# Statistics asked for later, small products moved into a projection, a table loaded ahead and a reordered last tile, in an attention and ternary feed-forward kernel

**Trace summary.** One profiled execution on the slowest core, in us unless ns is written; L12 is line 12 of the kernel. 1 busy time (PEld: TensorE's weight loads), 2 busy tenths in 40 slices (PEclk: granted clock), 3 DMA queues, 4 the chain that ended last, 5 costly groups with the idle time before them and its releaser, 6 DMA issues.

```text
span 2598.4 us, 41240 instructions; the slowest of 8 cores (2595.0 to 2598.4 us)
## 1 busy us (share of the span) xinstructions
PE 2550.4 (98%) x12486; PEld 1170.4 (45%) x12486; DVE 1663.4 (64%) x2284; ACT 1257.9 (48%) x1811; POOL 81.6 (3%) x123
## 2 busy tenths in 40 slices
PE   5999999999999999999999999999999999999998
PEld 2444444444444444444444444444444444444443
DVE  2554456777777775657657667667667657657544
ACT  2355554544444453653653653653653653653542
POOL 1000000000000000000000000000000000000000
PEclk8999999999999999999999999999999999999999
DMA  9555544554555412324324324424423423423322
GB/s 180 139 186 178 172 153 128 161 147 142 142 158 155 137 55 82 105 94 141 123 94 140 124 94 138 126 94 133 132 92 132 134 88 129 141 87 127 112 87 93
DMA packets 108421, 329.98 MB, mean 127 GB/s; under 512 B 8626, under 2 KB 25266, under 8 KB 100018
## 3 DMA queue, kind: packets, MB, share of 16 engines
q1 hardware_dynamic: 80706, 235.06, 28.5%
q0 software_dynamic: 27504, 92.28, 13.0%
HBM read 272.78 MB, written 65.01 MB: 130 GB/s over the span
## 4 chain that ended last, share of the span: by engine, by line
PE 95%; DMA 1%; DVE 1%; issue 1%; ACT 1%; POOL 0%; DVEq 0%; ACTq 0%; POOLq 0%
PE pb L595 29%; PE pv L564 13%; PE pb L522 9%; PE psm L564 8%; PE pb L459 8%; PE stsq L564 8%; PE pb L494 8%; PE pb L470 8%; DMA prep<-wk_n 1%; PE pv L509 1%; PE pv L481 1%; PE pb L424 1%; DVE ff L972 0%; DVE ffold L982 0%; ACT acc L834 0%
## 5 line engine op out<-in xcount | busy, mean ns | idle before, releaser
L595 PE MATMUL pb<-hop,wur 128*128 128x512 bf16 x3584 | 788.4, 379 | 1.2 <-DVE acc L1220 1.0
L595 PEld LDWEIGHTS pb<-hop,wur 128*128 128x128 fp8e4 x3584 | 350.4, 98 | 425.3 <-issue 6.8
L564 PE MATMUL pv<-xop,wur 128*128 128x512 f16 x1536 | 386.2, 379 | 1.0 <-DVE t L1159 0.2
L564 PE MATMUL psm<-xop,wur 128*128 128x512 f16 x1024 | 262.6, 379 | 1.3 <-ACT t L874 1.1
L564 PE MATMUL stsq<-xop,wur 128*128 128x512 f16 x1024 | 262.8, 379 | 0.0
L494 PE MATMUL pb<-xns,wgs 128*128 128x512 bf16 x1024 | 240.3, 380 | 0.0
L564 PEld LDWEIGHTS pv<-xop,wur 128*128 128x128 fp8e4 x1536 | 146.3, 97 | 188.9 <-issue 20.9
L522 PE MATMUL pb<-qs,wos 128*128 128x512 bf16 x1024 | 226.3, 379 | 0.2 <-DVE qs L1116 0.2
L459 PE MATMUL pb<-xns,wa 128*128 128x512 bf16 x1024 | 223.6, 379 | 1.8 <-ACT wa L731 0.9
L470 PE MATMUL pb<-wvs,xns 128*128 128x512 bf16 x1024 | 223.6, 379 | 0.0
L1182 DVE TENSOR_TENSOR hop<-hop,h 128x512 bf16<-128x512 bf16 x128 | 54.5, 426 | 220.0 <-ACT h L817 220.0
(11 more groups left out here) (132 smaller groups left out, 2914.0 us busy)
## 6 DMA issues: line engine op xcount, KB each, us to landing
wur<-wq SPq DMA_DIRECT2D x256, 448.0 KB, 3.6
stg<-wu_t SPq DMA_DIRECT2D x64, 1024.0 KB, 5.5
xf<-x_t SPq DMA_DIRECT2D x64, 512.0 KB, 4.7
out_t<-acc POOLq DMA_DIRECT2D x31, 1024.0 KB, 6.6
xmid<-xmo SPq DMA_DIRECT2D x16, 1024.0 KB, 9.8
xr<-xmid POOLq DMA_DIRECT2D x32, 512.0 KB, 6.6
wq<-wt POOLq DMA_DIRECT2D x32, 448.0 KB, 5.7
xb<-xmid POOLq DMA_DIRECT2D x7, 2048.0 KB, 20.8
```

Source lines behind the costliest of these rows:

```text
L564: mm = e.matmul(bank[:], w[:, OP[P], kc, :], xop[:, OP[P], kc, :], start=(P in (1, 2, 5) and kc == 0), stop=(kc == 3), skip_group_check=True)
L595: mm = e.matmul(bank[:], wur[unit_2(q, k // 4) % RING][:, OP[P], k % 4, :], hop[:, k, OP[P], :], start=(P in (1, 2, 5) and k == 0), stop=( ...
```

**Old kernel.**

| | before |
|---|---|
| median of 3 runs, us | 2601.13 |
| span of the profiled execution, slowest core, us | 2598.4 |
| TensorE busy, us (share) | 2550.4 (98%) |
| VectorE busy, us (share) | 1663.4 (64%) |
| ScalarE busy, us (share) | 1257.9 (48%) |
| mean granted TensorE clock, 8 cores | 0.996 to 0.998 |
| one 512-column product of L595, mean ns | 379 |
| one add of a finished output tile (L1220), mean ns | 688 |

**Computes.**

```python
x = x + attn(layernorm(x))        # Q,K,V,gate = x@W.T; chunks of 32 tokens
#   S = (Qc @ Kc.T) * decay**(i-j) (causal), O = S @ Vc
#   attn(x) = (sigmoid(x@W_g.T) * O) @ W_o.T + x
x = x + ffn(layernorm(x))
#   W -> ternary: clip(round(W / mean|W|), -1, 1)
#   ffn(x) = gelu(x@W1t.T + b1) @ W2t.T + b2      (1024 -> 4096 -> 1024)
```

**Modification.** In attention tile 14, `fstats(0, 0)` stands after the scores instead of before them, and `fstats(0, 1)` after tile 5 of the output projection instead of after tile 3 of the gate; VectorE's folds for it are spread over the gate multiplies, and ScalarE's `means(0, 1)` comes after the attention statistics of tile 15. In later blocks `fstats(b + 1, 0)` follows `f2(1, q + 2)` instead of preceding it. The two threshold products of tile 5 stand inside its output projection. ScalarE evaluates one Gelu on a scratch element after the last attention tile. In the last output tile product 6 comes before 2, product 7 before 3, and product 4 is made in two halves of 256 columns, the second in another bank; the four last stores become five and go out from SyncE's queue instead of GpSimd's.

```diff
@@ sync
+            for k, (s_e, d, t) in enumerate(((s_e11, 3, 0), (s_e22, 7, 1), (s_e12, 7, 0))):
+                e.wait_ge(s_e, q + 1)
+                e.dma_start(bass.AP(out_t, d * 128 * T + b * BLK + t * SUB, [[T, 128], [1, SUB]]),
+                            acc[:, d, t * SUB:(t + 1) * SUB]).then_inc(s_outq[k], 16)
+            for h in (0, 1):
+                e.wait_ge(s_eend, h + 1)
+                e.dma_start(bass.AP(out_t, 3 * 128 * T + b * BLK + SUB + 256 * h, [[T, 128], [1, 256]]),
+                            acc[:, 3, SUB + 256 * h:SUB + 256 * h + 256]).then_inc(s_outq[3 + h], 16)
...
@@ tensor, attention tile
                     mm.then_inc(s_v, 1)
-                if i == nsub - 2:
-                    fstats(0, 0)
...
                 mm.then_inc(s_S, 1)
+                if i == nsub - 2:
+                    fstats(0, 0)
...
-                    if do == 3 and i == nsub - 2:
-                        fstats(0, 1)
...
                     mm.then_inc(s_wop, 1)
-                if i == THETA_SUB:
-                    e.wait_ge(s_theta, 1)
-                    e.wait_ge(s_cen, i + 2)
-                    e.matmul(psm[0:1, 0:NUNIT], onecol[:], pcol[:], start=True, stop=True).then_inc(s_misc, 1)
-                    e.wait_ge(s_theta, 3)
-                    e.matmul(psm[:, 0:2], ones1f[:], thr[:], start=True, stop=True).then_inc(s_misc, 1)
-                    e.wait_ge(s_theta, 4)
+                    if i == THETA_SUB and do == 3:
+                        e.wait_ge(s_theta, 1)
+                        e.wait_ge(s_cen, i + 2)
+                        e.matmul(psm[0:1, 0:NUNIT], onecol[:], pcol[:], start=True, stop=True).then_inc(s_misc, 1)
+                    if i == THETA_SUB and do == 6:
+                        e.wait_ge(s_theta, 3)
+                        e.matmul(psm[:, 0:2], ones1f[:], thr[:], start=True, stop=True).then_inc(s_misc, 1)
+                    if i == nsub - 2 and do == 5:
+                        fstats(0, 1)
@@ tensor, feed-forward block
                     for m in (2, 3):
+                        f2(1, q + m)
                         if p == 0 and b + 1 < nblk and m == 2:
                             fstats(b + 1, 0)
-                        f2(1, q + m)
+                        if b == nblk - 1 and p == 1 and m == 3:
+                            break
                         f2(7, q + m - 1)
...
-            tail[0](7, tail[1])
-            tail[0](4, tail[1])
+            q = nblk * 8 - 1
+            f2(7, q - 1)
+            f2(5, q)
+            f2(6, q)
+            f2(2, q)
+            f2(4, q - 1)
+            f2(7, q)
+            f2(3, q)
+            for h in (0, 1):
+                e.wait_ge((s_e22, s_e11)[h], q + 1)
+                bank = (ga[q % 2][:, 0:256], gb[:, 256:512])[h]
+                for k in range(8):
+                    mm = e.matmul(bank, wur[unit_2(q, k // 4) % RING][:, OP[4], k % 4, :],
+                                  hop[:, k, OP[4], 256 * h:256 * h + 256],
+                                  start=(h == 1 and k == 0), stop=(k == 7), skip_group_check=True)
+                mm.then_inc(s_qend, 1)
@@ scalar
-                    if do == 3 and last2:
-                        means(0, 1)
...
                 if last2:
+                    means(0, 1)
                     rows_rstd(0)
+
+            e.wait_ge(s_const, 80)
+            e.activation(thr[0:1, 0:1], ldec[:], AF.Gelu, bias=0.0, scale=1.0).then_inc(s_pre, 1)
@@ vector, attention tile
-                    fvar(0, 0)
                 e.wait_ge(s_S, i + 1)
...
                 if last2:
-                    fchunks(0, 1, 0)
+                    fvar(0, 0)
+                    fold_a(0, 1, 0, 0)
...
                     if last2 and dc == 0:
-                        fchunks(0, 1, 1)
+                        fold_a(0, 1, 0, 1)
+                    if last2 and dc == 1:
+                        fold_b(0, 1, 0)
                     if last2 and dc == 2:
-                        fvar(0, 1)
+                        fold_c(0, 1, 0)
+                        fold_a(0, 1, 1, 0)
+                    if last2 and dc == 3:
+                        fold_a(0, 1, 1, 1)
+                    if last2 and dc == 4:
+                        fold_b(0, 1, 1)
+                    if last2 and dc == 5:
+                        fold_c(0, 1, 1)
...
+                    if do == 4 and i == THETA_SUB:
+                        e.wait_ge(s_misc, 2)
+                        for w in (0, 1):
+                            e.tensor_reduce(thr[:, w:w + 1], psm[0:1, 16 * w:16 * w + 16], AX.X,
+                                            ALU.add).then_inc(s_theta, 1)
+                    if do == 6 and last2:
+                        fvar(0, 1)
@@ vector, end
             fin(q, "22")
-            fin(q, "21")
+            fin(q, "12")
+            e.wait_ge(s_e21, q - 3)
+            e.wait_ge(s_qend, 1)
+            dst = acc[:, 3, SUB:2 * SUB]
+            e.tensor_tensor(dst, ga[q % 2][:], dst, ALU.add).then_inc(s_eend, 1)
+            e.wait_ge(s_qend, 2)
+            e.wait_ge(s_eend, 1)
+            dst = acc[:, 3, SUB + 256:2 * SUB]
+            e.tensor_tensor(dst, gb[:, 256:512], dst, ALU.add).then_inc(s_eend, 1)
```

More of the change, by code:

```diff
@@ L144, in build_core_program @@
         s_out = [sem(f"s_out{m}") for m in range(4)]
-        s_outq = [sem(f"s_outq{k}") for k in range(4)]
+        s_outq = [sem(f"s_outq{k}") for k in range(5)]
         s_f = {p: sem(f"s_fp{p}") for p in range(1, 8)}
@@ L177, in build_core_program @@
         s_op = sem("s_op")
+        s_qend = sem("s_qend")
+        s_eend = sem("s_eend")
+        s_pre = sem("s_pre")
         ps = lambda n: stk.enter_context(nc.psum_tensor(n, [128, SUB], F32))
@@ L335, in sync @@
                 load_wur(u)
+            b = nblk - 1
+            q = 8 * b + 7
+            for k, (s_e, d, t) in enumerate(((s_e11, 3, 0), (s_e22, 7, 1), (s_e12, 7, 0))):
[6 more added lines that the diff above has]
+                            acc[:, 3, SUB + 256 * h:SUB + 256 * h + 256]).then_inc(s_outq[3 + h], 16)
+            for k in range(5):
+                e.wait_ge(s_outq[k], 16)
         def gpsimd(e):
@@ L374, in gpsimd @@
                     if b == nblk - 1 and m == 3:
[L375 to L379, removed]
                         continue
@@ L389, in gpsimd @@
             e.wait_ge(s_out[3], 16 * (nblk - 1))
-            for k in range(4):
-                e.wait_ge(s_outq[k], 16)
         def tensor(e):
@@ L396, in stats1 @@
                 if j == nsub - 1:
-                    e.wait_ge(s_mean, 2)
-                    e.wait_ge(s_fmsq, 2)
-                    e.wait_ge(s_fvar, 2)
+                    e.wait_ge(s_mean, 1)
+                    e.wait_ge(s_fmsq, 1)
+                    e.wait_ge(s_fvar, 1)
+                if j == THETA_SUB + 2:
+                    e.wait_ge(s_theta, 4)
                 if j >= 1:
@@ L410, in fstats @@
                     e.wait_ge(s_fvar, n)
-                else:
-                    e.wait_ge(s_cen, nsub - 1)
-                    e.wait_ge(s_var, nsub - 1)
+                if j == 0:
+                    e.wait_ge(s_cen, nsub - 1 + t)
+                    e.wait_ge(s_var, nsub - 1 + t)
                 if j >= 1 and t == 0:
@@ L601, in tensor @@
             e.wait_ge(s_var, nsub)
+            e.wait_ge(s_mean, 2)
+            e.wait_ge(s_fmsq, 2)
             e.wait_ge(s_go, 8 * nsub)
@@ L1123, in vector @@
                     var1(i + 1)
+                if i == THETA_SUB:
+                    e.wait_ge(s_abs, NUNIT)
+                    e.nop().then_inc(s_theta, 1)
                 e.wait_ge(s_xadd, i + 1)
@@ L1361, in vector @@
                         part(q + 3, "5")
+                        if not nxt:
+                            part(q + 3, "U")
                         fin(q + 3, "11")
@@ L1367, in vector @@
                             fnorm(b + 1, 3, 1)
-                        part(q + 3, "U")
-                        if nxt:
+                            part(q + 3, "U")
                             sums(b + 1, 1)
-                        fin(q + 3, "12")
-                        if nxt:
+                            fin(q + 3, "12")
                             sums(b + 1, 2)
```

**Predicted.** TensorE was taken to bound the kernel, busy for 2550.4 of 2598.4 us; 5.3 + 3.4 + 1.1 + 1.1 + 3.8 = 14.7 us led from 2601.1 to 2586.4 us, range 2580 to 2593.

**Outcome.** Change in run time: -0.71%.

The changed kernel takes 2583.2 us (median of 9 runs) against 2601.18 us for the kernel before (median of 9): 18.0 us less, a ratio of 0.9929 with a 95% interval of 0.9914 to 0.9945. It is faster by 0.7%, within 2%, and inside the range of 2580 to 2593 us; the forecast was 2586.4 us. In some executions the cores of one die ran at a lower clock and took longer; ratios, intervals and traces are of executions without that.

The account below looks back on a forecast made before the run.

Parts of the forecast that it names:

- Gelu table: Start of the feed-forward part: TensorE's 1.1 us wait for t goes, winning 1.1 us.
- the wait forecast for the second threshold product: Inside the output projection, VectorE still behind after its normalization: the second small product waits about 0.8 us.
- Later blocks: Later feed-forward blocks: seven waits for the first statistics, 3.4 us in all, go behind a 1.7 us product.
- Tile 14: Hand-over from attention to feed-forward: 4.7 us of waits and 1.6 us slow stretch won, 1.0 us given back; net 5.3 us.
- slow clock: Gate matmuls after the longer wait in the hand-over to feed-forward: slow stretch, with the small ones, put at 1.6 us.
- new waits: Hand-over to feed-forward: VectorE must fit the folds between the gate multiplies, expected to give back 1.0 us.
- strongest way to the other side: Gate multiplies: VectorE holds TensorE over 3 us, clock falls, next normalization some 10 us late; about 2603 us, no separate chance.
- Threshold: Threshold products moved into the projection: waits of 0.5, 0.5 and 0.9 us go, about 0.8 us comes; net 1.1 us.
- End: Kernel end: 1.0 us wait removed, half-width add about 0.3 us, smaller store from the other queue 2.5 us; net 3.8 us.

**Why the prediction was right, and which of its terms were mis-sized.**

The prediction said that TensorE bounds the kernel, that only stretches in which it stands still and what follows its last matmul can be won, and summed five such terms to 14.7 us (2586.4 us). Measured were 18.0 us (2583.2 us), inside its range of 2580 to 2593 us. Where the time would be won was right. Of the sizes, three were too small (the statistics of the later blocks, the threshold, and slightly the Gelu table) and one too large (the end), which by luck offsets part of the shortfall. In two steps the mechanism was wrong too: the wait forecast for the second threshold product didn't come, and at the end the last bytes move later behind the last matmul than before, not sooner.

**The main cause of the outcome** is that TensorE no longer stops for VectorE's feed-forward statistics. In the traces that is 9.8 of 16.3 us: 5.3 us in attention tile 14, where the statistics of feed-forward block 0 are made, and 4.5 us in the feed-forward blocks. With the order of the seven later statistics alone put back the feed-forward part took 1564.4 instead of 1559.9 us; with tile 14 alone put back the stretch from tile 6 to tile 15 took mostly 542.6 instead of 537.1 us. The other 6.5 us are the end of the kernel, the threshold and the table.

**Later blocks: forecast 3.4 us, measured 4.5.** The prediction took the listed waits (seven of 0.49 us) as the cost. A listed wait starts only where the last matmul's 0.379 us end, while in a dense row, one matmul directly behind the other, the next would have started after 0.216 us. So a stop (TensorE standing still) between two such matmuls costs its listed time plus 0.379 - 0.216 = 0.163 us: 7 x 0.65 = 4.6 us.

**Gelu table: forecast 1.1 us, argued to be 1.2 to 1.3.** TensorE waited 1.09 us at the start of the feed-forward part for a copy by ScalarE (tile t), which stood behind the load of the Gelu table and the first Gelu; with the load moved ahead the wait is gone. Timeline of the kernel before, core 5:

```profile
1028.30 1.28 ACT L801 ACT_TABLE_LOAD   x1 [1.13 <-DVE t L1149]
1029.60 0.72 ACT L801 ACTIVATE hop<-t,b1s 128x512 bf16<-128x512 f32 x1
1030.22 0.57 ACT L874 COPY t<-psm 128x512 f32<-128x512 f32 x1
1031.04 1.02 PE L564 MATMUL psm<-xop,wur 128*128 128x512 f16 x4 [1.09 <-ACT t L874]
```

The feed-forward part gained 6.95 us; without the 4.5 us of the statistics 2.45 are left, and this wait and the one ahead of the last product (1.01 us), each with 0.163 us, make 2.4. These two weren't run by themselves; that both waits have gone from the list is shown, their price is argued.

**Tile 14: forecast 5.3 us, measured 5.26.** The prediction summed 4.7 us of waits and 1.6 us of slow clock, and gave 1.0 us back for new waits. The slow clock is shown: with this tile alone put back, two cores kept their clock and lost 3.9 us, and the six on which it fell lost 5.5 us (four) and 6.7 (two). The new waits came, 1.0 us in all on six of eight cores, 0.8 us and smaller ones for the gate multiplies, as VectorE has the folds between them:

```profile
942.88 0.38 PE L517 MATMUL pv<-smt,vs 128*128 128x128 bf16 x4 [0.84 <-DVE qs L1146]
```

The prediction's strongest way to the other side, that these waits grow past 3 us and make the clock fall, didn't happen: the largest is 0.85 us, and the granted clock of 935 to 945 us is 1.00 on all eight cores, where it was 0.83 on all eight before.

**Threshold: forecast 1.1 us, measured 1.98.** The prediction took 1.9 us of waits less a new wait of 0.8 us, as VectorE would be late for the second of the two small products inside the projection. That step failed: no such wait is in the list. Timeline of the changed kernel, core 5:

```profile
411.24 5.35 PE L530 MATMUL pb<-qs,wos 128*128 128x512 bf16 x24
415.65 0.69 DVE L1171 TENSOR_TENSOR xmo<-pb,xf 128x512 bf16<-128x512 f32 x1
416.25 0.23 DVE L1177 TENSOR_REDUCE thr<-psm 1x1 f32<-1x16 f32 x2
416.41 1.27 DVE L1171 TENSOR_TENSOR xmo<-pb,xf 128x512 bf16<-128x512 f32 x2
416.63 0.35 PE L539 MATMUL psm<-thr,ones1f 1*128 1x2 f32 x2
```

Behind its normalization VectorE has adds to catch up with, and the two reductions (L1177) go in after the first of them. The second small product (L539) starts at 416.63, where a dense row would have had it at 411.24 + 24 x 0.216 = 416.42, so VectorE costs 0.2 us there and not 0.8. The overlap adds less here than the 0.163 us for each stop: three stops of 1.86 us listed would make 2.35 us by it, less these 0.2, and 1.98 were measured. On top, three cores of eight before paid 1.7 us of lower clock behind those three stops, which the prediction left out, as the core of its rows doesn't show it. With the threshold products alone put back 2.0 us came back on every core and 1.65 us more on one.

**End: forecast 3.8 us, measured 1.2 + 2.1 = 3.3.** The wait ahead of the last product went (the 1.2 us are that wait with its overlap, argued as above). What follows the last matmul fell from 6.9 to 4.8 us where 2.8 us had been forecast, 0.3 for a smaller add and 2.5 for a smaller store from the other queue. The queue alone is worth more than the whole: with the same stores issued by GpSimd it is 8.2 us on most cores, 3.4 us more. Some 3.2 us of this lie between the last byte moved and the end of the span, 3.8 to 3.9 us with GpSimd's queue (3.6 to 3.7 before) and 0.6 to 0.7 with SyncE's. The step that failed is that a smaller last store would be through sooner: the last bytes move 4.1 to 4.2 us behind the last matmul, where they moved 3.2 to 3.3 us behind it before. What made them later isn't separated. Not only was the last store halved, the last tile was also reordered, and the store of 1024 KB ahead of the last ones is issued 3.8 us before the last matmul ends instead of 6.7. Whether one whole store from SyncE would end sooner than two halves wasn't tried. The Trainium skill, DMA: Bandwidth & Descriptors, section "Latency and other measured facts", gives about 600 ns to the first byte for the hardware queues and about 1 us for GpSimd's. A difference of this size is seen in the bytes, which end 0.2 to 0.5 us later from GpSimd's queue on seven of eight cores; the 3.2 us behind the last byte are no matter of the first.

**What stays open.** The parts add up to 16.3 us on one core, the span averaged over the traced cores fell by 16.6 us, averaged over all cores of six executions before and eight after by 17.6, and the medians of the slowest core by 18.0. So the traced execution before was a short one and the traced one after a long one, by 1.0 us together. The remaining 0.4 us, and which parts the executions without a trace differ in, stay open: the start of the first tile alone scatters over 4 us between cores and runs. With one part put back, the medians are 5.7 us (later statistics), 6.4 (tile 14), 2.5 (threshold) and, of two executions, 3.5 and 5.1 us (GpSimd's queue) above the changed kernel's, the first three 0.5 to 1.2 us more than their stretches; the changed kernel wasn't run beside them. Why the clock fell on some cores and not on others behind the same stop is open too.

**What to carry to other kernels.**

Where one engine is 98% busy, add up its stops one by one, and take each at its listed idle time plus the overlap that a dense row would have had (here 0.379 - 0.216 = 0.163 us). Measured from one matmul to another on the same core, seven stops of the statistics came out so within 0.2 us in all (4.6 and 4.5), two stops in tile 14 against two new ones within 0.1 (4.0 and 3.9), but three stops around tiny products did not (2.35 less 0.2, and 1.98). A statistic or a small product on that engine costs no wait if a product that needs nothing of it is put ahead of it, so that the slower engine's part is done when its turn comes. Read more than one core: a lower clock behind a stop may show on three cores of eight and not on the one whose page is shown. At the end of a kernel, ask both when the last bytes move and how long the queue takes from there to the end of the span.

**What the runs showed of the hardware.**

- A fall of TensorE's clock behind a stop is not sure. Behind a single stop of 3.16 us all eight cores before had it; behind one of 3.4 us, with tile 14 put back, six (3.37 us) had it and two (3.46 and 3.37 us) did not. Behind three stops of 0.5, 0.5 and 0.9 us within some 2 us, three cores had it in one trace and one in another; the 32 cores of the four kernels without these three stops kept the full clock there. Where cores with and without a fall can be compared, it cost 1.6 to 2.8 us.
- ScalarE's table load took 1.28 us, and off TensorE's path costs nothing:

```profile
1002.98 1.28 ACT L821 ACT_TABLE_LOAD   x1
1004.27 0.20 ACT L821 ACTIVATE thr<-ldec 1x1 f32<-1x1 f32 x1
```

  In the kernel before the same load stood at 1028.30 us, behind the first matmuls of the feed-forward part.
- The span ended 4.8 us behind the last matmul with the five last stores from SyncE's queue, and about 8.2 us behind it with GpSimd's. The difference lies behind the last byte: 0.6 to 0.7 us against 3.8 to 3.9. In the other three kernels with SyncE's queue most cores are at 4.5 to 4.9 us, but seven of 24 at 3.6 to 3.9; there the last bytes move 2.4 us behind the last matmul instead of 3.8 to 4.2, and the two halves land in 2.2 to 2.4 us instead of 3.7 to 4.1.
